# State space mixer: channels on partitions through the scan, column-tiled values, and an output stage by blocks of 512 tokens

**Profile.** The page is one execution under the profiler, slowest core; times in us unless marked ns, Lnnn a source line. Parts: engine busy times, 40 slices in busy tenths (PEclk is TensorE's granted clock), DMA queues, the critical chain, the costliest instruction groups (busy, mean ns, idle before and its releaser), DMA issues. The chain is left out here.

```text
span 3934.1 us, 52898 instructions
## 1 busy us (share of the span) xinstructions
PE 3289.1 (84%) x19821; PEld 1802.6 (46%) x19821; DVE 2430.3 (62%) x4087; ACT 1753.1 (45%) x3035; POOL 1679.1 (43%) x1274
## 2 busy tenths in 40 slices
PE   5999999999969789589979985664787786895898
PEld 3333333333323688532233334554474574354566
DVE  6776667666555789742135447998775764766211
ACT  2223233323335567478942227773573663112332
POOL 3455555655653678542224433443631531351000
PEclk9999999999989899799989997887898897966899
DMA  1000000000000000000010000000001000000100
GB/s 42 1 1 1 1 1 1 1 1 1 1 25 1 1 2 1 2 4 2 2 52 0 0 0 17 1 1 34 1 1 40 1 7 6 6 1 2 44 1 11
DMA packets 23371, 31.22 MB, mean 8 GB/s; under 512 B 9514, under 2 KB 19476, under 8 KB 22292
## 3 DMA queue, kind: packets, MB, share of 16 engines
q1 hardware_dynamic: 23124, 27.92, 2.2%
HBM read 26.15 MB, written 1.05 MB: 7 GB/s over the span
## 5 line engine op out<-in xcount | busy, mean ns | idle before, releaser
L492 ACT ACTIVATE prob<-ring 128x1024 f32<-128x1024 f32 (+1 forms) x320 | 287.1, 897 | 670.9 <-PE ring L389 670.9
L557 POOL TENSOR_TENSOR prob<-prob 128x1024 f32<-128x1024 f32 (+3 forms) x240 | 467.2, 1947 | 261.4 <-PE outs L405 153.7
L649 DVE TENSOR_REDUCE bank_max<-ring 128x2 f32<-128x1024 f32 (+1 forms) x320 | 337.9, 1062 | 120.4 <-PE ring L450 114.4
L386 PE MATMUL ring<-q,k 64*128 64x512 f32 (+3 forms) x1280 | 314.6, 569 | 2.9 <-DVE bank_max L649 2.9
L405 PE MATMUL outs<-prob,v 128*64 128x512 f32 (+3 forms) x1280 | 306.0, 557 | 3.3 <-POOL prob L586 2.7
L1424 ACT ACTIVATE prob<-scores 128x1024 f32<-128x1024 f32 (+3 forms) x320 | 266.2, 895 | 42.6 <-PE scores L1365 42.5
L1122 PE MATMUL weights<-diag_rz,picked 128*128 128x128 f32 x2048 | 241.9, 279 | 39.7 <-ACT diag_rz L1032 23.5
L1004 POOL TENSOR_TENSOR all_sums<-sim_tile 128x1024 f32<-128x1024 f32 x128 | 247.9, 1967 | 60.2 <-DVE picked L1088 36.0
L2012 PE MATMUL y<-wo,prod 128*128 128x128 f32 x1024 | 172.6, 347 | 109.2 <-DVE prod L2112 109.2
L1122 PEld LDWEIGHTS weights<-diag_rz,picked 128*128 128x128 f32 x2048 | 235.8, 194 | 44.7 <-ACT diag_rz L1032 23.9
L2012 PEld LDWEIGHTS y<-wo,prod 128*128 128x128 f32 x1024 | 166.5, 259 | 133.9 <-DVE prod L2112 133.9
(11 more groups left out here) (507 smaller groups left out, 7403.7 us busy)
## 6 DMA issues: line engine op xcount, KB each, us to landing
rope_tables<-const_xpos SPq DMA_DIRECT2D x2, 2048.0 KB, 7.2
w_all<-in_L_ffn_W SPq DMA_DIRECT2D x2, 2048.0 KB, 11.4
w_all<-in_L_ffn_Wd SPq DMA_DIRECT2D x1, 1728.0 KB, 14.8
w_all<-in_L_ffn_Wg SPq DMA_DIRECT2D x1, 1584.0 KB, 7.1
w_all<-in_L_ffn_Wu SPq DMA_DIRECT2D x1, 1584.0 KB, 11.0
wqkv<-in_L_ffn_wqkv SPq DMA_DIRECT2D x2, 768.0 KB, 9.5
X<-in_L_attn_resid_pre SPq DMA_DIRECT2D x1, 1024.0 KB, 4.8
wq<-in_L_ffn_w_q SPq DMA_DIRECT2D x1, 1024.0 KB, 7.1
```

What stands on the lines that cost most here:

```text
L386: nc.tensor.matmul(ps[:, h * BANK:h * BANK + w], k32[r, p % 2, k * P:(k + 1) * P], q32[r, p % 2, cols], start=True, stop=False)
L492: nc.scalar.activation(prob[:, n % PROBS, :].rearrange(two, h=2)[:, :, 0:w], ring(("qk", n)).rearrange(two, h=2)[:, :, 0:w], ACT.Exp).then ...
L557: nc.gpsimd.tensor_tensor(to, to, prob[:, n % PROBS, :].rearrange(two, h=2)[:, :, 0:w], ALU.add).then_inc(S["summed"], 1)
L649: nc.vector.tensor_reduce(bmax[:, :, t, j], both[:, :, 0:w], axis=AX_X, op=ALU.max).then_inc(S["dve_used"], 1)
```

**Old kernel.**

| what | us |
|---|---|
| median of 3 runs | 3933.69 (3930.27 to 3944.08) |
| the profiled execution | 3935.81, its span 3934.1 |
| busy in the span: TensorE, VectorE, ScalarE, GpSimd | 3289.1, 2430.3, 1753.1, 1679.1 |
| granted TensorE clock, mean of the span | 0.913 |
| convolution stage | 3334.0 to 3426.2 of the span |
| turning stage | 3426.2 to 3438.7 |
| scan | 3438.7 to 3577.0 |
| gating | 3577.0 to 3584.6 |
| norm and output projection | 3584.6 to 3628.6 |
| additions and last projection | 3628.6 to 3646.4 |

**Reference program.**

```python
zxbcdt = x @ W_in                              # x is the layer-normed residual
z = zxbcdt[..., :D_INNER]                      # D_INNER = 256
xBC = zxbcdt[..., D_INNER:D_INNER + CONV_DIM]  # 256 + 2 * 64
dt = softplus(zxbcdt[..., -NHEADS:] + dt_bias) # NHEADS = 8, HEADDIM = 32
xBC = silu(causal_conv(xBC, conv_w) + conv_b)  # 16 taps
xs, Bm, Cm = xBC[..., :256], xBC[..., 256:320], xBC[..., 320:]
dA = exp(dt * -exp(A_log))
def step(h, (dA_t, x_t, dt_t, B_t, C_t)):
    h = h * dA_t + einsum('bh,bhp,bn->bhpn', dt_t, x_t, B_t)
    return h, einsum('bhpn,bn->bhp', h, C_t)
y = scan(step, h0) + D * xs
y = y * silu(z)
y = y * rsqrt(mean(y * y) + 1e-05) * norm_w
y = y @ W_out
t = y / sqrt(1.0 + y * y)
return t @ W_nl + b_nl + x                     # and added to the residual X
```

**Modification.** The scan keeps channels on partitions. Its outputs `Yt` are [channels, tokens]: the values inside a chunk are products with 32 stationary columns (`xdt` of a head) that go to four column tiles by `tile_position`, with 128 moving columns each. The decay from the chunk's start is spread over channels on ScalarE (`aX`) and summed on TensorE, and the totals of all chunks come from one product ahead of the loop. The turning of x and B goes into the scan (x is copied by ScalarE, B by VectorE), and so do the gating (GpSimd) and the squares (ScalarE). Buffers change: the decay sums have one pair of PSUM banks instead of two, `CB` and the outputs have two banks. The C rows move to partition 0 during the convolution. The output stage takes blocks of four tiles, the mean square comes from products with a column of ones, the norm weights go into `W_out`, GpSimd adds the residual and the bias and multiplies, and the last projection is in the same stage. Loads are issued ahead of the layer norm.

```diff
def l3_mixer(nc, X, K, W):
...
-                l3_turn(nc, K, xc, xs, Bt, CT)
-            l3_scan(nc, K, W, dt, a, xs, Bt, BC, CT, Yo, NS, NH, HD)
...
-                    nc.vector.tensor_tensor(Yo[:, 0:NT // 2, :], Yo[:, 0:NT // 2, :], gate[:, 0:NT // 2, :], ALU.mult)
...
-        project_add(nc, K, Z, w_nl, w_nl_loaded, X)
+            l3_conv(nc, K, W, xT, w_in, xc, CT, NS)
+            l3_scan(nc, K, dt, a, xc, CT, gate, skip, state, scan_loaded, Yt, squares, NS, NH, HD)
 def l3_gate_dt(nc, sp, K, rows, loaded, xT, w_in, gate, dt, a, NH):
...
+                nc.tensor.matmul(psZ[:, n % 2, :], w_in[:, c * P:(c + 1) * P], xT[:, b * BANK:(b + 1) * BANK], start=True, stop=True).then_inc(S["z_ready"], 1)
...
-def l3_turn(nc, sp, K, xc, xs, Bt, CT):
...
+def l3_scan(nc, sp, K, dt, a, xc, CT, gate, skip, state, loaded, Yt, squares, NS, NH, HD):
...
-    psE = sp.ps("sums_between", [P, 2, 2, BANK])
...
+    psE = sp.ps("sums_between", [P, 2, BANK])
+    psG = sp.ps("CB_and_B_turned", [P, 2, BANK])
+    psX = sp.ps("x_turned_and_sums", [P, BANK])
+    psY = sp.ps("from_state_and_within", [P, 2, BANK])
     psS = sp.ps("state", [P, BANK])
...
+            def gated(q):
...
+                nc.gpsimd.tensor_tensor(Yt[:, :, chunk(q)], Yt[:, :, chunk(q)], gate[:, :, chunk(q)], ALU.mult).then_inc(S["gated"], 1)
...
-                nc.gpsimd.tensor_tensor(Y[:, q, :].rearrange(heads, h=NH), xs[:, q, :].rearrange(heads, h=NH), bcast(drow[:, :].unsqueeze(2), [P, NH, HD]),
...
+            def decays(q):
                 pe.wait_ge(S["aU_ready"], q + 1)
+                if q >= 1:
+                    pe.wait_ge(S["e_done"], q)
+                for i in range(2):
+                    last = nc.tensor.matmul(psE[:, i, :], after[:, :], aU[:, q % 2, HPT * i:HPT * (i + 1), :].rearrange("p h t -> p (h t)"), start=True, stop=True)
+                last.then_inc(S["seg_ready"], 1)
                 if q >= 2:
...
+                    pe.wait_ge(S["gm_ready"], q - 1)
+                nc.tensor.matmul(psG[:, q % 2, 0:P], BC[0:NS, chunk(q)], CT[:, chunk(q)], start=True, stop=True)
+                nc.tensor.transpose(psG[:, q % 2, P:P + NS], BC[0:NS, chunk(q)], K.ident[0:NS, 0:NS]).then_inc(S["g_ready"], 1)
                 if q >= 1:
...
-                nc.tensor.matmul(psG[:, P:P + NH], K.causal_k[:, :], a[:, q, :], start=True, stop=True)
-                nc.tensor.matmul(psG[0:NS, P + 16:P + 16 + NH], K.ones[:, 0:NS], a[:, q, :], start=True, stop=True).then_inc(S["g_ready"], 1)
+                    pe.wait_ge(S["r_done"], q)
+                for c in range(2):
+                    nc.tensor.transpose(psX[:, c * P:(c + 1) * P], xc[c][:, chunk(q)], K.ident[:, :])
+                pe.wait_ge(S["aX_ready"], q + 1)
+                for c in range(2):
+                    last = nc.tensor.matmul(psX[:, DI + c * P:DI + (c + 1) * P], aX[:, q % 2, c * P:(c + 1) * P], K.causal_k[:, :], start=True, stop=True)
+                last.then_inc(S["x_ready"], 1)
...
             def outputs(q):
...
                 if q >= 1:
                     pe.wait_ge(S["updated"], q)
...
+                if q >= 2:
+                    pe.wait_ge(S["mixed"], q - 1)
+                for c in range(2):
+                    nc.tensor.matmul(psY[:, q % 2, c * P:(c + 1) * P], state[:, q % 2, c * HALF:(c + 1) * HALF], CT[:, chunk(q)], start=True, stop=True)
                 pe.wait_ge(S["xw_ready"], q + 1)
...
+                nc.tensor.matmul(psS[0:NS, 0:DI], Bt[:, q % 2, :], xw[:, q % 2, :], start=True, stop=True).then_inc(S["state_ready"], 1)
                 pe.wait_ge(S["mt_ready"], q + 1)
...
-                    last = nc.tensor.matmul(psD[:, h * HD:(h + 1) * HD], MT[:, q % 2, h, :], xdt[:, q % 2, h * HD:(h + 1) * HD], start=True, stop=True)
+                for c in range(2):
+                    for i in range(HPT):
+                        h = HPT * c + i
+                        last = nc.tensor.matmul(psY[i * HD:(i + 1) * HD, q % 2, DI + c * P:DI + (c + 1) * P], xdt[:, q % 2, h * HD:(h + 1) * HD], MT[:, q % 2, h, :],
+                                                start=True, stop=True, tile_position=(0, i * HD))
...
+            def square(q):
...
+                nc.scalar.activation(squares[:, :, chunk(q)], Yt[:, :, chunk(q)], ACT.Square).then_inc(S["squared"], 1)
+            def expand(q):
...
+                nc.scalar.copy(aX[:, q % 2, :].rearrange(heads, h=NH), bcast(a[:, q, :].unsqueeze(2), [P, NH, HD])).then_inc(S["aX_ready"], 1)
...
+                nc.scalar.copy(xs[:, q % 2, :], psX[:, 0:DI]).then_inc(S["x_copied"], 1)
...
+                nc.scalar.activation(R[:, q % 2, :], psX[:, DI:2 * DI], ACT.Exp).then_inc(S["r_done"], 1)
...
+            def results(q):
+                dve.wait_ge(S["within_ready"], q + 1)
+                dve.wait_ge(S["r_done"], q + 1)
+                nc.vector.tensor_tensor(off[:, :], psY[:, q % 2, 0:DI], R[:, q % 2, :], ALU.mult).then_inc(S["off_scaled"], 1)
+                dve.wait_ge(S["off_scaled"], q + 1)
+                for c in range(2):
+                    nc.vector.scalar_tensor_tensor(out=mix[:, c, :], in0=xc[c][:, chunk(q)], scalar=skip[:, c:c + 1], in1=off[:, c * P:(c + 1) * P],
+                                                   op0=ALU.mult, op1=ALU.add).then_inc(S["skip_added"], 1)
+                dve.wait_ge(S["skip_added"], 2 * (q + 1))
+                nc.vector.tensor_tensor(Yt[:, :, chunk(q)], mix[:, :, :], psY[:, q % 2, DI:2 * DI].rearrange("p (c t) -> p c t", c=2),
...
+                if q >= 1:
+                    results(q - 1)
+                    dve.wait_ge(S["updated"], q)
...
-def l3_out(nc, sp, K, W, Y, Z):
+def l3_out(nc, sp, K, Yt, squares, wo, nw, w_nl, rows, loaded, xn, X):
...
+            def project(b):
+                pe.wait_ge(S["squashed"], b + 1)
...
+                for j in range(TPB):
+                    last = nc.tensor.transpose(psT[:, j * P:(j + 1) * P], Z[:, b % 2, j, :], K.ident[:, :])
+                last.then_inc(S["turned"], 1)
...
+                for j in range(TPB):
+                    last = nc.tensor.matmul(psO[:, j * D:(j + 1) * D], ZT[:, b % 2, j * P:(j + 1) * P], w_nl[:, :], start=True, stop=True)
+                last.then_inc(S["projected"], 1)
...
+            for b in range(NB):
...
+                for j in range(TPB):
+                    t = b * TPB + j
+                    for c in range(2):
+                        last = nc.tensor.matmul(psM[:, b % 2, 2 * j:2 * j + 2], squares[:, c, t * P:(t + 1) * P], K.ones[:, 0:2], start=(c == 0), stop=(c == 1))
+                last.then_inc(S["ms_ready"], 1)
...
+                for j in range(TPB):
+                    t = b * TPB + j
+                    for c in range(2):
+                        last = nc.tensor.matmul(psY[:, b, j * D:(j + 1) * D], Yt[:, c, t * P:(t + 1) * P], wn[:, c, :], start=(c == 0), stop=(c == 1))
                 last.then_inc(S["y_ready"], 1)
...
+            for b in range(NB):
+                project(b)
...
+            def norms(b):
+                act.wait_ge(S["y_scaled"], b + 1)
+                nc.scalar.activation(q[:, b % 2, :], y[:, tiles(b), :].rearrange("p t n -> p (t n)"), ACT.Square).then_inc(S["sq_done"], 1)
...
+                nc.scalar.activation(norm[:, b % 2, :], q[:, b % 2, :], ACT.Sqrt, bias=K.ones[:, 0:1]).then_inc(S["norm_done"], 1)
...
+            for b in range(NB):
+                act.wait_ge(S["ms_ready"], b + 1)
+                nc.scalar.activation(root[:, tiles(b)], psM[:, b % 2, 0:2 * TPB:2], ACT.Sqrt, scale=1.0 / DI, bias=K.eps[:, 0:1]).then_inc(S["root_ready"], 1)
+                if b >= 1:
+                    norms(b - 1)
+            norms(NB - 1)
...
+            nc.gpsimd.tensor_tensor(X[:, :, :], X[:, :, :], bcast(rows[:, :].unsqueeze(1), [P, NT, D]), ALU.add).then_inc(S["b_added"], 1)
...
+                nc.gpsimd.tensor_tensor(Z[:, b % 2, :, :].rearrange("p t n -> p (t n)"), y[:, tiles(b), :].rearrange("p t n -> p (t n)"), inverse[:, b % 2, :],
+                                        ALU.mult).then_inc(S["squashed"], 1)
...
+                nc.vector.tensor_tensor(y[:, tiles(b), :], psY[:, b, :].rearrange("p (t n) -> p t n", t=TPB), bcast(rms[:, tiles(b)].unsqueeze(2), [P, TPB, D]),
+                                        ALU.mult).then_inc(S["y_scaled"], 1)
...
+                nc.vector.reciprocal(inverse[:, b % 2, :], norm[:, b % 2, :]).then_inc(S["inv_done"], 1)
...
+                nc.vector.tensor_tensor(xb, xb, psO[:, :], ALU.add).then_inc(S["added"], 1)
...
+            scaled(0)
+            scaled(1)
+            inverted(0)
+            scaled(2)
+            inverted(1)
+            scaled(3)
+            inverted(2)
+            dve.wait_ge(S["b_added"], 1)
+            added(0)
+            inverted(3)
+            for b in range(1, NB):
+                added(b)
```

(205 more changed lines are left out.)

134 lines of the change are left out of this document (58 added, 76 removed).

**Forecast.** The prediction took TensorE to set the scan's pace and barriers and hand-overs the part from gating to the end; -12.5 us (turning), -12 (scan) and -23 (output) gave -48 us, 3885 us, range 3853 to 3911 us.

**Effect.** The edit saved 2.3% of the run time.

The changed kernel takes 3843.59 us (median of 4 runs, 3840.91 to 3855.55) against 3936.85 us (median of 4) before: ratio 0.977 as estimated from these runs, 95% interval 0.9752 to 0.9788 (the quotient of the two medians is 0.976). The profiled execution, 3855.55 us with a span of 3853.8 us, is the slowest of the four.

What follows compares the result with a forecast made beforehand.

Steps and rivals of the forecast that it cites:

- the turning stage: Separate stage before the scan that turns x and B: it goes as a stage, -12.5 us, its transposes returning inside the scan.
- the scan: Stage paced by TensorE, 8.3 us per chunk before: forecast 126 us, -12 us.
- the output part: From gating to the end, merged into one stage: 46 us with barriers instead of 69.4, -23 us.
- fewer thin products should hold the clock somewhat higher; I take 7.3 us per chunk: Scan: a somewhat higher TensorE clock gives 7.3 us per chunk, with 9 us for start and end 126 us.
- the forecast's 9 us for the ends: Scan: 9 us taken for its start and end, on top of 7.3 us per chunk.
- TensorE's work stays about 8 us per chunk at the same clock: Scan: spread decay (0.9 us) and turns of x and B (about 0.7 us) take back the gain on the values.
- The overlap on column tiles: Scan, values inside a chunk: over four pieces at a time, so about 0.8 us per chunk instead of 2.6.
- VectorE grows by half a microsecond per chunk and stays below TensorE: Scan: VectorE's 5.4 us per chunk grows by about half a microsecond, staying below TensorE's 7.3 us.
- The strongest way to the other side: Scan: TensorE's in-order waits on four engines keep the clock low, 182 us, kernel near 3945 us; slower given 0.02.

**Why the prediction was wrong.**

The forecast was 3885 us, from -12.5 us for the turning stage, -12 for the scan and -23 for the output part. The median is 3843.59 us. The direction and the turning stage were right and the cost of the work nearly so; the scan's granted clock was not.

**The main cause: TensorE's clock in the scan.** The scan fell from 138.3 to 98.4 us. Before, its mean granted clock was 0.69, and chunks of the same work took 10.88 us at 1.2 GHz and 5.84 us at 2.4 GHz, with TensorE busy all the time in both; after, it is 0.93, and chunks take 5.0 to 5.7 us at 2.4 GHz. By these figures (an estimate) the old chunk would have cost 0.2 to 0.9 us more than the new at full clock, 3 to 14 us over 16 chunks; the slow chunks were the rest of the 40. What held the clock down were the products with few moving columns, by the runs that edit them alone. In the old kernel, putting only the values inside a chunk on column tiles with 128 moving columns brought the scan to 98.9 us at 0.89 and the kernel to 3893.93 us. Widening only the two sums of the decays from 8 to 128 columns gave TensorE more work, and still brought the scan to 107.8 us at 0.95 and the kernel to 3900.86 us. In the new kernel, the old values (32 moving columns) alone left the clock at 0.91 (scan 112.3 us); the old values together with an 8-column sum brought it back to 0.71 and the scan to 139.6 us. So each kind alone left the clock up, and both together in a chunk took it down.

**The step that failed** is "fewer thin products should hold the clock somewhat higher; I take 7.3 us per chunk", from which the forecast took 12 us off the scan. The direction was right and the size was far off: chunks took 4.99 to 5.66 us, and the scan lost 39.9 us. The forecast scaled the work by an average clock, as if the average were a property that shifts a little. It was a mixture of two levels, and the row of a full-clock chunk (5.84 us) was in the trace to price the case in which the slow level disappears: 16 chunks of about 5.8 us and the forecast's 9 us for the ends are 102 us (an estimate), where 126 was forecast and 98.4 measured.

**"TensorE's work stays about 8 us per chunk at the same clock", where it was 8.3: nearly right.** A chunk's busy time at full clock is 4.99 to 5.17 us against 5.84, 11 to 15% less. The forecast put the spread decay and the turns of x and B against the gain on the values, and left out that the two sums with 8 columns go: 7.0 and 4.9 us in the scan before, 0.74 us per chunk. The overlap on column tiles came out as read from another sublayer: 10.4/16 = 0.65 us per chunk, forecast 0.8. The Trainium skill, in "TensorEngine Tiling (Array Packing)", When to Use Tiling, advises swapping stationary and moving operand and tiling columns four ways where the moving side has 32 columns; the trace agrees on its time (10.4 us, against 32.8 us for as many untiled pieces of 128 moving columns in a run without the tiles).

**VectorE grows by half a microsecond per chunk and stays below TensorE: wrong at the new pace.** It did not grow (86.4 us in the scan before, 85.7 after), but TensorE fell below it: in a late chunk VectorE is busy 5.55 of 5.66 us, TensorE 5.17, and TensorE waits 0.5 us for VectorE's `mixing`. About 1.6 of the 5.55 us are one pair of operations that GpSimd holds up (the last section).

**The output part as one stage: nearly right, with luck in it.** Forecast 46 us, measured 42.5 and 44.8 at clocks of 0.65 and 0.54. Its 64 pieces with two moving columns cost 13.8 us and the 64 full ones 15.0, together what was forecast (29). That price came from a stretch before at a clock of 0.63, and the new stage happened to run as low. At 0.89 the same stage took 33.3 us, in the changed kernel with the old values and an 8-column sum put back. That fewer barriers and hand-overs made the gain is argued; no run edited this stage.

**The strongest way to the other side**, a low clock through the whole scan with 182 us, did not happen; the clock went the other way. The Trainium skill, in "TensorE: Matmul & The Clock Gate", What's actually happening, says that throttling is the default and activity releases it; the trace agrees on two levels. The busy share of the records did not tell which of them was granted here: TensorE was busy 10.88 of 10.88 us at the lower and 5.84 of 5.84 at the higher.

**What stays open:** the stages explain 79 us; the medians differ by 93. Both profiles of the changed kernel (3855.55 and 3857.29 us) were the longest of their runs (the fastest 3840.0). The tail, 33.3 to 44.8 us long with the clock, could hold the difference, but no faster execution was traced; the three faster runs beside the first profile had a mean clock of 0.926 to 0.928 over the whole span, the profiled one 0.923, which fits. Why the clock needs both kinds to fall was not separated further. Nor is it known why 16 pieces with two moving columns in the tail took 3.41 us in the changed kernel and 1.84 us in the one with both kinds of thin products put back into the scan: few moving columns brought the lower level in the scan, and did not settle it in the tail.

**What to carry to other kernels.**

Where a stage's granted clock lies between the two levels, read single steps of it: if equal work takes 10.88 us in one and 5.84 in another, price the change for both levels, not for their mean. Products with 8 or 32 moving columns behind a full weight load are suspect even if they are cheap, where several kinds stand in one step as here; widening them can pay (a scan 30.5 us shorter with two sums widened from 8 to 128 columns) though it adds work. After such a gain look at once for the next engine in line, here VectorE.

**What the runs showed of the hardware that had not been expected.**

A product with 128 moving columns took no longer than one with 32 behind a 128-column weight load: 281 against 284 ns each, 32.8 against 33.0 us for 256 (one product's time overlaps the next's, so the busy time is less than their sum). At 2.4 GHz a whole chunk took 6.20 us with either.

Short operations of VectorE were stretched while GpSimd worked. In the changed kernel's timeline on VectorE, two pairs of the same operation, the first while GpSimd's `a_upto` runs (2.03 us from 3506.34), the second after the last of those:

```profile
3506.27 2.25 DVE L3014 SCALAR_TENSOR_TENSOR skip_and_state<-x_conv,D_of_channel,from_state 128x128 f32<-128x128 f32 x2
...
3511.91 0.61 DVE L3014 SCALAR_TENSOR_TENSOR skip_and_state<-x_conv,D_of_channel,from_state 128x128 f32<-128x128 f32 x2
```

The first pair ends at 3508.5 us, just behind `a_upto` (3508.4 us). The Trainium skill, in "SBUF — State Buffer", Who interferes with whom, says that VectorE operations with two SBUF inputs and GpSimd operations that read SBUF take a shared port pair in turn, each for its whole instruction; these two rows agree.

The kernel before shows the same picture on another operation (groups by line in the scan, before and after):

```profile
L3025 DVE TENSOR_TENSOR state_decayed<-state,chunk_decay 64x256 f32<-64x256 f32 x16 | 28.6, 1788 | 0.0
L3039 DVE TENSOR_TENSOR state_decayed<-state,chunk_decay 64x256 f32<-64x256 f32 x16 | 8.2, 513 | 0.0
```

There one `state_decayed` ran from 3515.67 to 3517.78 us, and `a_upto` from 3514.63 to 3517.50. After the change `a_upto` meets `skip_and_state` in most chunks instead, whose 32 operations take 28.6 us in the scan.
